# A triangular MLP at the end of a two-layer language tower: row statistics in two parts, and the normalisation shared by VectorE and ScalarE

## The chip, the cores and the metric

The kernel runs on one core of a Trainium2 chip. A core has TensorE (matrix products and transposes, called PE in the profile), VectorE (DVE), ScalarE (ACT), GpSimd (POOL) and SyncE (SP, which here only starts transfers). Each engine works through its own list of instructions in order and waits on counters (semaphores) that the others raise. The metric is the device time of one execution in microseconds (us); the lower the better.

## The reference, cut to what matters

The input is 64 sequences of 256 token ids. They go through an embedding, an attention layer, a mixture of experts, a state-space layer (Mamba-like) and a last part, with a layer norm ahead of each. Only the last part is touched. `h` is the sum so far, 64 x 256 rows of 128 numbers:

```
m = mean(h, axis=-1); v = var(h, axis=-1)
x = (h - m) / sqrt(v + 1e-5)
u = gelu(x @ tril(W1).T + b1)          # exact Gelu, W1 and W2 are 128 x 128
h = h + u @ tril(W2).T + b2
```

Rows are normalised one by one over their 128 numbers; the two products run over those 128 numbers too.

## The kernel before, in words

The 16,384 rows lie in SBUF as `h3`: 128 partitions, and 128 chunks (NCH) of 128 numbers. A sequence is two chunks (CH = 2). Two rolling loops matter here. `rolling` writes the first and last rounds of a loop out by hand and puts four rounds at a time into a hardware loop; within a round each engine does stages of several items, an item being one stage further on in each round (`valid(lag)` says that the stage of item k - lag has work).

**The sequence loop** (the state-space layer, 64 items, five stages of lag) ends with `h3` rows of sequence i being written on DVE (L1516, counter `k_fin`); two rounds later DVE takes `bn_stats` of them (L1478, counter `k_bn`), which gives six numbers for each chunk in `h3_bns`. Its last rounds, k = 64 to 68, have fewer and fewer stages. TensorE ends it with the output product of the last sequence (L892).

**Between the loops** DVE turns the 128 x 6 numbers of all chunks into mean and variance (L1526 to L1531, six instructions of 128 columns), ACT takes the square root (L1160, which needs the Sqrt table), and DVE the reciprocal (L1534).

**The last loop** (32 tiles, NT, of four chunks, TD, three stages of lag) is the MLP:

- DVE, round k: normalise tile k, four instructions of 128 x 128 (L1542, `(h - mean) * rstd`, written to `xn`, which has two buffers); then add tile k - 3's second product to `res` (L1550, from PSUM, written to `fin`, which has four buffers; counter `m_fin`).
- PE, round k: four transposes of tile k - 1 (L956, wait for `m_xn`); first product of tile k - 2 (L962); second product of tile k - 3 (L968).
- ACT, round k: copy the transposed tile k - 1 out of PSUM (L1167); Gelu with bias for tile k - 2 (L1171, which needs the Gelu table).
- POOL, round k: `res` of tile k = `h3` + b2 (L642, 128 x 512, four buffers; waits until `m_fin` shows that tile k - 4 is done).
- SP: store `fin`, 256 KB a tile.

TensorE and POOL begin this part only when `k_fin` shows 64 (all `h3` rows written); each other step waits for the data of the engine ahead of it. DVE's

Of the kernel before, what the change touches and what calls it, by code (L numbers as in the profile page):

```python
# [18 lines left out]
ALU = mybir.AluOpType  # L19
ACT = mybir.ActivationFunctionType  # L20
AX = mybir.AxisListType

P = 128
BANK = 512
EPS_LN = 1e-5
# [4 lines left out]
def lm_tower(nc, x, emb, attn_w, router_w, w1, b1, w2, b2, gamma, beta,  # L30
             W_in, conv_w, conv_b, A_log, dt_bias, Dskip, norm_w, W_out,
             tri_w1, tri_b1, tri_w2, tri_b2, out):
    B, T = x.shape
    V, D = emb.shape
# [13 lines left out]
    CH = T // P  # L48
    NCH = B * CH
# [9 lines left out]
    with ctx:  # L59
# [48 lines left out]
        half_pow = sb("half_pow", [P, 1])  # L108
        eps_ln = sb("eps_ln", [P, 1])
# [10 lines left out]
        tok_r = x_hi[0:B, 0, :]  # L120
        sel_r = x_hi[0:B, 1, 0:B]
        h3 = arena[:, :]
# [41 lines left out]
        stat = sb("stat", [P, 16])  # L164
# [78 lines left out]
        def rounded(name, shape):  # L243
# [43 lines left out]
        h3_bns = sb("h3_bns", [P, NCH, 6])  # L287
        TD = 4
        phase()
        NT = NCH // TD  # L290
        h3_s = take([P, 5, NCH])
        xn = take([P, 2, TD, D])
# [11 lines left out]

        names = """ld_att ld_w1 w1_cut ld_ffn ld_rout ld_h const_ok zero_ok tok_ld tok_r tok_b tok_used dchain e_var
            e_sd e_ln e_pe e_cp e_tanh e_exp e_cnt e_cnta e_den e_rden w_tr w_trc at_w at_num at_h at_c at_sq at_ss at_sd at_rs at_x at_t at_s r_lg r_gd r_ge row_st0 row_st1 x_mask x_cnt x_hot x_hit x_hotu x_slot ring0 ring1 ring2
            ring3 ld_d0 ld_d1 ld_d2 ld_d3 ga0 ga1 ga2 ga3 st0 st1 st2 st3 f_tr n_hi n_lo f_up f_relu f_dn f_xb n_sum n_bn
            n_var n_sd f_ug f_y g_ha n_rs g_x g_tx g_cx s_raw s_v s_e s_l s_dt f_st f_sdm m_xn m_xt m_xtc m_1 m_gel  # L310
# [3 lines left out]
        S = {n: sem(n) for n in names}  # L314

        class Chain:
# [8 lines left out]
            def link(self, ins):  # L325
                self.n += 1
                ins.then_inc(self.sem, 1)
                self.eng.wait_ge(self.sem, self.base + self.n)
# [23 lines left out]
        def wait_past(eng, name, value):  # L352

            if not (isinstance(value, int) and value <= 0):
                eng.wait_ge(S[name], value)
# [118 lines left out]
        def _(pool):  # L474
            g = nc.gpsimd
# [32 lines left out]
            for k in range(B // GA):  # L508
                q, s, c = k % 4, k % 2, k % 3
# [15 lines left out]
            for i in range(NX + 2):  # L525
# [5 lines left out]
                k = i - 2  # L531
# [103 lines left out]
            pool.wait_ge(S["k_fin"], B)  # L635
            def mlp_pool(m, r, valid):
                k = 4 * m + r
                if valid(0):
                    now = k - 3 if isinstance(k, int) else pool.snap(k - 3)
                    pool.wait_ge(S["k_fin"], B)  # L640
                    wait_past(pool, "m_fin", now)
                    g.tensor_tensor(res[:, r], h3[:, bass.ds(k * TD * P, TD * P)].rearrange("p (c d) -> p c d", d=D),  # L642
                                    trib2_bc[:, :].unsqueeze(1).to_broadcast([P, TD, D]), ALU.add).then_inc(S["m_res"], 1)
# [5 lines left out]
        def _(pe):  # L649
# [15 lines left out]
            for n in range(B // 2):  # L665
                wait_past(pe, "tok_used", n - 3)
                for b in range(2 * n, 2 * n + 2):
                    last = mm(bank[4 + n % 4][0:V, (b % 2) * T:(b % 2 + 1) * T], sel_r[:, b:b + 1].to_broadcast([B, V]), tok_r, start=True, stop=True)
                last.then_inc(S["tok_b"], 1)
                if n == 23:  # L670
                    pe.wait_ge(S["ld_rout"], 16 * N_ROUT)
                    for c in range(4):
                        last = t.transpose(bank[0][:, c * P:(c + 1) * P], win_rows[:, c, :], ident[:, :])
# [4 lines left out]
                    for c in range(DI // P):  # L678
                        last = t.transpose(bank[1][:, (2 + c) * P - 64:(3 + c) * P - 64], wout_rows[:, c * P:(c + 1) * P], ident[:, :])
# [18 lines left out]
            for k in range(B // GA + 5):  # L698
# [5 lines left out]
                if 0 <= k - 3 < B // GA:  # L704
                    pe.wait_ge(S["at_x"], k - 2)
                    wait_past(pe, "at_s", k - 4)
                    for j in range(GA):
                        last = t.transpose(bank[(3, 7)[(k - 3) % 2]][:, j * V:(j + 1) * V], xrows[:, (k - 3) % 4, j, :], ident[0:V, 0:V])
# [10 lines left out]
            for c in range(NTILE * TOPK // 4):  # L719
                pe.wait_ge(S["x_hot"], c + 1)  # L720
                for j in range(4):
                    q = 4 * c + j
                    last = mm(bank[4][:, 0:NSL], lo_hot[c % 2][:, j, :], hi_row[:, q % HOT, :],
                              start=(q == 0), stop=(q == NTILE * TOPK - 1))
# [224 lines left out]
            def mlp_pe(m, r, valid):  # L949
                k = 4 * m + r  # L950
                if valid(1):
                    q = (r - 1) % 2
                    pe.wait_ge(S["m_xn"], k)
                    wait_past(pe, "m_xtc", k - 2)
                    for c in range(TD):
                        last = t.transpose(bank[q][:, c * P:(c + 1) * P], xn[:, q, c, :], ident[:, :])  # L956
                    last.then_inc(S["m_xt"], 1)
                if valid(2):
                    q = r % 2
                    pe.wait_ge(S["m_xtc"], k - 1)  # L960
                    wait_past(pe, "m_gel", k - 3)
                    mm(bank[2 + q][:, :], tri1_T[:, :], xnT[:, q, :], start=True, stop=True).then_inc(S["m_1"], 1)  # L962
                if valid(3):
                    q = (r - 1) % 2
                    pe.wait_ge(S["m_gel"], k - 2)
                    wait_past(pe, "m_fin", k - 4)
                    for c in range(TD):
                        last = mm(bank[4 + q][:, c * P:(c + 1) * P], gel[:, q, c * P:(c + 1) * P], tri2_T[:, :], start=True, stop=True)  # L968
                    last.then_inc(S["m_2"], 1)
# [5 lines left out]
        def _(act):  # L975
            a = nc.scalar
# [180 lines left out]


            act.wait_ge(S["f_st"], 1)
            a.activation(h3_s[:, 3, :], h3_s[:, 2, :], ACT.Sqrt, bias=eps_ln[:, :], scale=1.0 / D).then_inc(S["f_sdm"], 1)  # L1160
            def mlp_act(m, r, valid):
                k = 4 * m + r
                if valid(1):
                    q = (r - 1) % 2
                    act.wait_ge(S["m_xt"], k)
                    wait_past(act, "m_1", k - 2)
                    a.copy(xnT[:, q, :], bank[q][:, :]).then_inc(S["m_xtc"], 1)  # L1167
                if valid(2):
                    act.wait_ge(S["m_1"], k - 1)
                    wait_past(act, "m_2", k - 3)  # L1170
                    a.activation(gel[:, r % 2, :], bank[2 + r % 2][:, :], ACT.Gelu, bias=trib1_col[:, :]).then_inc(S["m_gel"], 1)  # L1171
# [5 lines left out]
        def _(dve):  # L1177
# [242 lines left out]

            P_X, P_BC, Z, SEG, Y, TURN, SC, OUT = bank

            def step(m, r, valid):
                k = 4 * m + r
                if valid(2):
# [68 lines left out]
                if valid(2):  # L1494
                    i, s, q = k - 2, (r - 2) % 2, (r - 2) % 4
                    dve.wait_ge(S["k_yo"], i + 1)
                    dve.wait_ge(S["k_egx"], i + 1)
                    dve.wait_ge(S["k_ys"], i + 1)
                    for h in range(H):
                        part = y[:, s, 1, h * HD:(h + 1) * HD]  # L1500
                        last = v.scalar_tensor_tensor(out=part, in0=SC[:, DI + h * HD:DI + (h + 1) * HD], scalar=edge1[:, s, h:h + 1], in1=part,  # L1501
                                                      op0=ALU.mult, op1=ALU.add)
                    last.then_inc(S["k_yf"], 1)
                if valid(3):
                    i, s, q = k - 3, (r - 3) % 2, (r - 3) % 4
                    dve.wait_ge(S["k_pw"], 2 * i + 2)
                    wait_past(dve, "k_fin", i - 1)
                    v.reciprocal(rinv[:, s, 1, :], rinv[:, s, 0, :]).then_inc(S["k_rs"], 1)
                if valid(3):
# [5 lines left out]
                    for c in range(CH):  # L1515
# [5 lines left out]
            rolling(dve, step, B, 4, 5, 2)  # L1521


            dve.wait_ge(S["k_bn"], B)
            col = [h3_bns[:, :, c] for c in range(6)]
            v.tensor_tensor(h3_s[:, 0, :], col[1], col[4], ALU.add)  # L1526
            v.tensor_tensor(h3_s[:, 1, :], col[1], col[4], ALU.subtract)  # L1527
            link(v.tensor_tensor(h3_s[:, 2, :], col[2], col[5], ALU.add))  # L1528
            v.tensor_scalar(h3_s[:, 0, :], h3_s[:, 0, :], 0.5, None, ALU.mult)  # L1529
            link(v.tensor_tensor(h3_s[:, 3, :], h3_s[:, 1, :], h3_s[:, 1, :], ALU.mult))  # L1530
            v.scalar_tensor_tensor(out=h3_s[:, 2, :], in0=h3_s[:, 3, :], scalar=D / 4.0, in1=h3_s[:, 2, :],  # L1531
                                   op0=ALU.mult, op1=ALU.add).then_inc(S["f_st"], 1)
            dve.wait_ge(S["f_sdm"], 1)
            link(v.reciprocal(h3_s[:, 4, :], h3_s[:, 3, :]))  # L1534

            def mlp_dve(m, r, valid):
                k = 4 * m + r
                if valid(0):
                    wait_past(dve, "m_xt", k - 1)
                    for c in range(TD):  # L1540
                        n = TD * k + c
                        last = v.tensor_scalar(xn[:, r % 2, c, :], h3[:, bass.ds(n * P, P)], h3_s[:, 0, bass.ds(n, 1)], h3_s[:, 4, bass.ds(n, 1)],  # L1542
                                               ALU.subtract, ALU.mult)
                    last.then_inc(S["m_xn"], 1)
                if valid(3):
                    q = (r - 3) % 4
                    dve.wait_ge(S["m_2"], k - 2)
                    dve.wait_ge(S["m_res"], k - 2)
                    wait_past(dve, f"st{q}", 16 * (m + (r - 3 - q) // 4 + (NX + 3 - q) // 4))
                    v.tensor_tensor(fin[:, q], bank[4 + q % 2][:, :].rearrange("p (c d) -> p c d", d=D), res[:, q], ALU.add).then_inc(S["m_fin"], 1)  # L1550
# [28 lines left out]
```

## Time and profile before

| | us |
|---|---|
| median of three runs | 1151.42 (1149.4 to 1151.46) |
| the profiled execution | 1154.21 |
| its span, first to last instruction | 1152.4 |
| TensorE busy | 963.0 (84%) |
| DVE busy | 966.6 (84%) |
| POOL busy | 841.4 (73%) |
| ACT busy | 657.4 (57%) |

Busy times are of the whole span; the last loop and the stretch ahead of it fill the last hundred microseconds only. The granted clock of TensorE is a share of full speed (2.4 GHz): 1.00, or 0.50 for 1.2 GHz. Times in rows count from the span's start.

### The profile page before, as it was taken

The page shows a single profiled execution, that of the slowest core. Times are in us where ns is not written, and L with a number is a line of the kernel's source. Part 1 is how long each engine was busy: PE and PEld are TensorE (multiplying, and loading weights), DVE is VectorE, ACT ScalarE, POOL GpSimd, SP SyncE. Part 2 cuts the span into 40 slices and gives each one's busy share as a digit, 9 for nine tenths or more (in the row PEclk, how much of TensorE's full clock was granted, in tenths as well). Part 3 has the DMA queues.
Part 4 walks back from the last instruction along what each step waited for, and adds up shares of the span by engine and source line. Part 5 has one row for each costly group of instructions (what it writes and reads, how often), then busy time and mean ns, then how long its engine had stood idle before and what let it go on. Part 6 is the DMA issues. An engine that isn't in the chain of part 4 may idle for free. (4 is left out here: it accounts for less than half of the span.)

```text
span 1152.4 us, 27412 instructions
## 1 busy us (share of the span) xinstructions
PE 963.0 (84%) x6319; PEld 835.9 (73%) x6319; DVE 966.6 (84%) x2670; ACT 657.4 (57%) x1886; POOL 841.4 (73%) x1179
## 2 busy tenths in 40 slices
PE   7593579999511258999999999999999999995987
PEld 4253479999500057998999999999999999984665
DVE  7887737777577727999999999999999999997997
ACT  6451046555322216777777777777777777773444
POOL 5470157777377607999999999999999999994443
PEclk9999999999855559999999999999999999997999
DMA  8121099999534400000000000000000000000333
GB/s 230 35 86 36 34 334 327 328 345 312 182 113 129 132 15 15 20 19 18 18 20 18 18 18 18 18 18 18 18 18 18 18 18 18 18 15 3 87 96 109
DMA packets 85745, 95.31 MB, mean 83 GB/s; under 512 B 9346, under 2 KB 70700, under 8 KB 85708
## 3 DMA queue, kind: packets, MB, share of 16 engines
q1 hardware_dynamic: 80908, 85.05, 22.8%
q0 software_dynamic: 4800, 9.84, 3.7%
q8 instruction: 14, 0.23, 0.1%
q14 instruction: 23, 0.19, 0.0%
HBM read 25.37 MB, written 24.90 MB: 44 GB/s over the span
## 5 line engine op out<-in xcount | busy, mean ns | idle before, releaser
L1463 DVE SCALAR_TENSOR_TENSOR late<-bank,tap_col,late 128x255 f32<-128x255 f32 (+2 forms) x384 | 154.9, 474 | 0.0
L519 POOL DMA_INDIRECT early<-xd,slot_row x82 | 78.7, 960 | 69.3 <-DVE slot_row L1317 50.6
L1453 DVE SCALAR_TENSOR_TENSOR late<-bank,tap_col,late 128x255 f32<-128x255 f32 (+2 forms) x192 | 92.1, 480 | 13.3 <-ACT late L1107 8.7
L519 POOL DMA_INDIRECT early<-yd,pos_u x68 | 64.4, 947 | 30.4 <-issue 14.6
L600 POOL TENSOR_TENSOR late<-late 128x512 f32<-128x512 f32 x64 | 81.7, 1276 | 5.5 <-DVE late L1501 3.9
L772 PE MATMUL bank<-ident,early 128*128 128x128 f32 x34 | 15.6, 460 | 80.8 <-ACT xT L1046 66.2
L1023 ACT ACTIVATE early<-bank,up_w 128x256 f32<-128x256 f32 x164 | 68.7, 474 | 20.0 <-PE bank L737 20.0
L747 PE MATMUL bank<-down_w,early 128*128 128x128 f32 x656 | 80.1, 276 | 0.0
L642 POOL TENSOR_TENSOR late<-arena,trib_bc 128x512 f32<-128x512 f32 x32 | 42.2, 1322 | 51.8 <-DVE late L1550 48.2
L747 PEld LDWEIGHTS bank<-down_w,early 128*128 128x128 f32 x656 | 77.0, 193 | 0.0
L612 POOL TENSOR_TENSOR late<-late 128x512 f32<-128x512 f32 x64 | 66.7, 1043 | 8.1 <-DVE late L1430 5.1
L737 PE MATMUL bank<-x_hi,up_w 128*128 128x256 f32 x328 | 70.9, 298 | 1.9 <-DVE x_lo L1324 1.0
L1099 ACT ACTIVATE late<-bank,bias_col,tap_col 128x256 f32<-128x256 f32 x64 | 36.2, 566 | 63.1 <-PE bank L900 62.8
L772 PEld LDWEIGHTS bank<-ident,early 128*128 128x128 f32 x34 | 6.2, 182 | 90.1 <-issue 38.7
L941 PE MATMUL bank<-win_T,late 128*128 128x256 f32 x256 | 70.9, 400 | 0.0
L593 POOL TENSOR_SCALAR_AFFINE_SELECT late<-late 128x1024 f32<-128x1024 f32 x64 | 70.0, 1093 | 0.5 <-ACT late L1084 0.5
L853 PEld LDWEIGHTS bank<-late 128*128 128x128 f32 x512 | 67.1, 191 | 3.4
L1014 ACT CAST x_hi<-bank 128x256 fp32r<-128x256 f32 x41 | 15.3, 373 | 94.7 <-PE bank L757 93.7
L892 PE MATMUL bank<-wout_T,late 128*128 128x128 f32 x512 | 68.5, 277 | 0.6 <-ACT late L1069 0.6
L900 PE MATMUL bank<-late,win_T 128*128 128x256 f32 x256 | 66.9, 384 | 0.5 <-ACT late L1147 0.5
L566 POOL TENSOR_TENSOR late<-late,d_bc 128x512 f32<-128x512 f32 x64 | 66.8, 1044 | 0.0
L813 PE MATMUL bank<-late 128*128 128x64 f32 x512 | 64.4, 268 | 0.1
(293 smaller groups left out, 3449.2 us busy)
## 6 DMA issues: line engine op xcount, KB each, us to landing
up_w<-arena SPq DMA_DIRECT2D x41, 514.0 KB
down_w<-arena SPq DMA_DIRECT2D x41, 448.0 KB, 4.4
out<-late SPq DMA_DIRECT2D x32, 256.0 KB, 2.3
rows_r<-sd SPq DMA_DIRECT2D x64, 102.0 KB
yd<-early SPq DMA_DIRECT2D x41, 128.0 KB, 4.0
sd<-up_w SPq DMA_DIRECT2D x34, 128.0 KB
late<-late SPq DMA_DIRECT2D x64, 64.0 KB, 1.9
hd<-down_w SPq DMA_DIRECT2D x16, 136.0 KB
```

The source lines that it names most:

```text
L519: g.indirect_dma_start(out=dst, out_offset=None, in_=src, in_offset=bass.IndirectOffsetOnAxis(ap=rows, axis=0)).then_inc(S[sem], 16)
L593: g.affine_select(out=decay[:, s], in_=decay[:, s], compare_op=ALU.is_ge, fill=0.0, base=0, pattern=[[0, CH], [0, H], [1, P]], channel_mul ...
L600: g.tensor_tensor(gated, y[:, s], zs[:, s], ALU.mult).then_inc(S["k_gt"], 1)
L737: last = mm(u[:, f * N2:(f + 1) * N2], up_w[:, s, w + ft * P:w + (ft + 1) * P], rows[:, s % 2, :], start=(n == 0), stop=(n == 2))
L747: last = mm(bank[4 + s % 2][:, j * D:(j + 1) * D], hid[:, s % 2, ft, j * P:(j + 1) * P], down_w[:, s, ft * D:(ft + 1) * D], start=(ft == 0 ...
L853: last = mm(Y[:, 0 * DI + h * HD:0 * DI + (h + 1) * HD], decay[:, s, 0, h, :], xdt[:, 0, h * HD:(h + 1) * HD], start=True, stop=True)
L892: last = mm(OUT[:, c * D:(c + 1) * D], gT[:, n, c * P:(c + 1) * P], wout_T[:, n, :], start=(n == 0), stop=(n == 1))
L900: last = mm(P_X[:, c * T:(c + 1) * T], win_T[:, DI + c * P:DI + (c + 1) * P], xpos[:, s, :], start=True, stop=True)
L941: last = mm(Z[:, c * DI:(c + 1) * DI], xpos[:, s, c * P:(c + 1) * P], win_T[:, 0:DI], start=True, stop=True)
L1023: last = a.activation(hid[:, s % 2, ft, :], bank[2 * (s % 2) + hb][:, f * N2:(f + 1) * N2], ACT.Relu, bias=up_w[:, s, 2 * F + ft:2 * F + f ...
L1453: v.scalar_tensor_tensor(out=acc[:, s, 2, j:T], in0=P_BC[:, 0:T - j], scalar=tap_col[:, 2, TAPS - 1 - j:TAPS - j], in1=acc[:, s, 2, j:T], ...
L1463: v.scalar_tensor_tensor(out=acc[:, s, n, j:T], in0=P_X[:, n * T:(n + 1) * T - j], scalar=tap_col[:, n, TAPS - 1 - j:TAPS - j], in1=acc[:, ...
```

## The change

1. **Statistics in two parts.** `spread(a, b)` holds the six instructions for chunks a to b. For chunks 0 to 123 it runs in round k = 66 of the sequence loop, on DVE, between the work of other stages; `inverse(a, b)` (reciprocal, and a new product, -mean * rstd) follows after the loop. Chunks 124 to 127 (the last two sequences) have their `spread` in round 1 of the last loop and their `inverse` in round 3; their square root is taken on POOL, as a power of 0.5, in POOL's round 2.
2. **Normalisation shared.** DVE does two of the four chunks of a tile, ACT the other two, as `Identity(scale * h + bias)` with scale = rstd and bias = -mean * rstd, each read per partition. ACT does so first thing in its round. TensorE waits for both (`m_xn`, and the new `m_xa`).
3. **Gelu table early.** After the Sqrt ACT runs a Gelu on one column, into an unused place.

```
+ def spread(a, b):                              # DVE
+     dve.wait_ge(S["k_bn"], b // CH)
+     ... (six instructions on columns a to b) ...then_inc(S["f_st"], 1)
+ def inverse(a, b):
+     link(v.reciprocal(h3_s[:, 4, part], h3_s[:, 3, part]))
+     v.scalar_tensor_tensor(out=h3_s[:, 1, part], in0=h3_s[:, 0, part], scalar=-1.0, in1=h3_s[:, 4, part],
+                            op0=ALU.mult, op1=ALU.mult).then_inc(S["f_nb"], 1)
  def step(m, r, valid):                         # DVE, sequence loop, ahead of stage valid(3)
+     if isinstance(k, int) and k == B + 2:
+         spread(0, NCH - 2 * CH)
...
- (six instructions on all columns)
  dve.wait_ge(S["f_sdm"], 1)
- link(v.reciprocal(h3_s[:, 4, :], h3_s[:, 3, :]))
+ inverse(0, NCH - 2 * CH)
  def mlp_dve(m, r, valid):
          wait_past(dve, "m_xt", k - 1)
-         for c in range(TD):
+         for c in range(TD // 2):
...
+     if isinstance(k, int) and k == 3:
+         dve.wait_ge(S["f_sdm"], 2)
+         inverse(NCH - 2 * CH, NCH)
+     if isinstance(k, int) and k == 1:
+         spread(NCH - 2 * CH, NCH)
+         dve.wait_ge(S["f_st"], 2)
+         v.tensor_scalar(h3_s[:, 2, 124:128], ..., 1.0 / D, EPS_LN, ALU.mult, ALU.add).then_inc(S["f_tail"], 1)

  def mlp_pool(m, r, valid):                     # POOL, ahead of its stage valid(0)
+     if isinstance(k, int) and k == 2:
+         pool.wait_ge(S["f_tail"], 1)
+         g.tensor_tensor(h3_s[:, 3, 124:128], h3_s[:, 2, 124:128], half_pow, ALU.pow).then_inc(S["f_sdm"], 1)

  def mlp_pe(m, r, valid):                       # TensorE, ahead of the transposes
      pe.wait_ge(S["m_xn"], k)
+     pe.wait_ge(S["m_xa"], k)

  act.wait_ge(S["f_st"], 1)                      # ACT
- a.activation(h3_s[:, 3, :], h3_s[:, 2, :], ACT.Sqrt, ...)
+ a.activation(h3_s[:, 3, 0:124], h3_s[:, 2, 0:124], ACT.Sqrt, ...)
+ a.activation(stat[:, 12:13], eps_ln[:, :], ACT.Gelu)
  def mlp_act(m, r, valid):
+     if valid(0):
+         act.wait_ge(S["f_nb"], 1 if isinstance(k, int) else 2)
+         wait_past(act, "m_xt", k - 1)
+         for c in range(TD // 2, TD):
+             n = TD * k + c
+             last = a.activation(xn[:, r % 2, c, :], h3[:, bass.ds(n * P, P)], ACT.Identity,
+                                 bias=h3_s[:, 1, bass.ds(n, 1)], scale=h3_s[:, 4, bass.ds(n, 1)])
+         last.then_inc(S["m_xa"], 1)
```

## Rows read from the trace of the kernel before

**Rows 1.** The chain that ended last, 1080 us to the end, shares by line.

```profile
by line: POOL late L642 31.9%; DVE late L1542 26.2%; DVE late L1550 17.5%; issue 7.4%; PE bank L968 3.9%; DVEq L1542 3.6%; PE bank L962 2.4%; POOLq L642 1.5%; PE bank L956 0.9%; POOLq L355 0.5%; DVEq L1548 0.2%
```

**Rows 2.** Timeline, one tile of the last loop: start, duration, engine, line, [idle before].

```profile
1073.76 0.69 DVE L1550 TENSOR_TENSOR late<-bank,late 128x512 f32<-128x512 f32 x1
1073.89 0.66 PE L956 MATMUL bank<-ident,late 128*128 128x128 f32 x4 [0.17 <-DVE late L1542]
1074.37 2.15 DVE L1542 TENSOR_SCALAR late<-arena,late 128x128 f32 x4
1074.39 1.02 PE L962 MATMUL bank<-late,tri_T 128*128 128x512 f32 x2
1074.59 0.59 ACT L1167 COPY late<-bank 128x512 f32<-128x512 f32 x1 [1.03 <-PE bank L956]
1074.65 1.27 POOL L642 TENSOR_TENSOR late<-arena,trib_bc 128x512 f32<-128x512 f32 x1 [1.15 <-DVE late L1550]
1075.25 1.05 PE L968 MATMUL bank<-tri_T,late 128*128 128x128 f32 x8
1075.45 0.69 ACT L1171 ACTIVATE late<-bank,trib_col 128x512 f32<-128x512 f32 x1 [0.28 <-PE bank L962]
...
1076.58 0.66 PE L956 MATMUL bank<-ident,late 128*128 128x128 f32 x4 [0.27 <-DVE late L1542]
```

**Rows 3.** Timeline of DVE alone, 1074.9 to 1075.5 us: the second of those four.

```profile
1074.62 1.38 DVE L1542 TENSOR_SCALAR late<-arena,late 128x128 f32 x1
```

**Rows 4.** Line 1542 from 1050 us: duration in ns, least/median/most.

```profile
L1542 DVE TENSOR_SCALAR late<-arena,late x128: 331/336/1385, 1060.2 to 1143.2; 128x128 f32 x112, 128x128 f32<-128x128 f32 x16
```

**Rows 5.** Timeline between the two loops.

```profile
1048.18 0.69 POOL L582 TENSOR_TENSOR late<-late,half_pow 128x2 f32<-128x2 f32 x1
...
1049.84 1.28 ACT L1160 ACT_TABLE_LOAD   x1
...
1051.97 0.61 DVE L1516 SCALAR_TENSOR_TENSOR arena<-bank,late 128x128 f32<-128x128 f32 x2 [2.63 <-PE bank L892]
...
1052.73 5.37 POOL L642 TENSOR_TENSOR late<-arena,trib_bc 128x512 f32<-128x512 f32 x4 [3.59 <-DVE arena L1516]
1053.40 0.83 DVE L1526 TENSOR_TENSOR late<-h_bns 128x128 f32<-128x128 f32 x1
...
1058.42 0.29 DVE L1531 SCALAR_TENSOR_TENSOR late<-late 128x128 f32<-128x128 f32 x1
...
1059.18 0.95 DVE L1534 RECIPROCAL late<-late 128x128 f32<-128x128 f32 x1 [0.47 <-ACT late L1160]
...
1061.43 2.05 PE L956 MATMUL bank<-ident,late 128*128 128x128 f32 x8 [9.55 <-DVE late L1542]
...
1064.12 1.28 ACT L1171 ACT_TABLE_LOAD   x1
...
1067.41 1.05 PE L968 MATMUL bank<-tri_T,late 128*128 128x128 f32 x8
...
1068.30 0.60 PE L956 MATMUL bank<-ident,late 128*128 128x128 f32 x4
...
1068.50 0.69 DVE L1550 TENSOR_TENSOR late<-bank,late 128x512 f32<-128x512 f32 x1 [3.81 <-PE bank L968]
```

**Rows 6.** One stretch: length, five engines' busy us (instructions), PE clock, DMA, GB/s.

```profile
1066.20:1067.40 1.20, 1.20 (x2) 0.39 (x2) 0.00 (x0) 0.54 (x1) 0.00 (x0) 0.59 0.00 0
```

**Rows 7.** ACT by line and shape, whole span: count, busy us, mean ns, idle before.

```profile
L1099 ACT ACTIVATE late<-bank,bias_col,tap_col 128x256 f32<-128x256 f32 x64 | 36.2, 566 | 63.1 <-PE bank L900 62.8
...
L996 ACT ACTIVATE xT<-xT,counts 68x128 f32<-68x128 f32 x64 | 20.3, 391 | 13.5 <-DVE counts L1205 12.6 <-PE bank L702 0.9
...
L1118 ACT ACT_TABLE_LOAD x1 | 1.3, 1283 | 0.0
```

**Rows 8.** The semaphore waits of the wait helper (L355), TensorE's sequencer: least/median/most ns.

```profile
L355 PEldq EVENT_SEMAPHORE  x717: 51/51/2222, 42.3 to 1146.7; - x180
```

**Rows 9.** Timeline of the end: the add of tile 29, the last with a full round.

```profile
1145.99 0.69 DVE L1550 TENSOR_TENSOR late<-bank,late 128x512 f32<-128x512 f32 x1 [1.78 <-PE bank L968]
```

More of the change, by code:

```diff
@@ L296, in lm_tower @@
         fin = take([P, 4, TD, D])
-        names = """ld_att ld_w1 w1_cut ld_ffn ld_rout ld_h const_ok zero_ok tok_ld tok_r tok_b tok_used dchain e_var
+        names = """m_xa f_nb f_tail f_pw ld_att ld_w1 w1_cut ld_ffn ld_rout ld_h const_ok zero_ok tok_ld tok_r tok_b tok_used dchain e_var
             e_sd e_ln e_pe e_cp e_tanh e_exp e_cnt e_cnta e_den e_rden w_tr w_trc at_w at_num at_h at_c at_sq at_ss at_sd at_rs at_x at_t at_s r_lg r_gd r_ge row_st0 row_st1 x_mask x_cnt x_hot x_hit x_hotu x_slot ring0 ring1 ring2
@@ L637, in mlp_pool @@
                 k = 4 * m + r
+                if isinstance(k, int) and k == 2:
+                    pool.wait_ge(S["f_tail"], 1)
+                    g.tensor_tensor(h3_s[:, 3, NCH - 2 * CH:NCH], h3_s[:, 2, NCH - 2 * CH:NCH], half_pow[:, :].to_broadcast([P, 2 * CH]),
+                                    ALU.pow).then_inc(S["f_sdm"], 1)
                 if valid(0):
@@ L1159, in _ @@
             act.wait_ge(S["f_st"], 1)
-            a.activation(h3_s[:, 3, :], h3_s[:, 2, :], ACT.Sqrt, bias=eps_ln[:, :], scale=1.0 / D).then_inc(S["f_sdm"], 1)
+            a.activation(h3_s[:, 3, 0:NCH - 2 * CH], h3_s[:, 2, 0:NCH - 2 * CH], ACT.Sqrt, bias=eps_ln[:, :], scale=1.0 / D).then_inc(S["f_sdm"], 1)
+            a.activation(stat[:, 12:13], eps_ln[:, :], ACT.Gelu)
             def mlp_act(m, r, valid):
                 k = 4 * m + r
+                if valid(0):
[3 more added lines that the diff above has]
+                        n = TD * k + c
+                        last = a.activation(xn[:, r % 2, c, :], h3[:, bass.ds(n * P, P)], ACT.Identity, bias=h3_s[:, 1, bass.ds(n, 1)],
+                                            scale=h3_s[:, 4, bass.ds(n, 1)])
+                    last.then_inc(S["m_xa"], 1)
                 if valid(1):
@@ L1421, in _ @@
             P_X, P_BC, Z, SEG, Y, TURN, SC, OUT = bank
+            def spread(a, b):
+                dve.wait_ge(S["k_bn"], b // CH)
+                part = slice(a, b)
+                col = [h3_bns[:, part, c] for c in range(6)]
+                v.tensor_tensor(h3_s[:, 0, part], col[1], col[4], ALU.add)
+                v.tensor_tensor(h3_s[:, 1, part], col[1], col[4], ALU.subtract)
+                link(v.tensor_tensor(h3_s[:, 2, part], col[2], col[5], ALU.add))
+                v.tensor_scalar(h3_s[:, 0, part], h3_s[:, 0, part], 0.5, None, ALU.mult)
+                link(v.tensor_tensor(h3_s[:, 3, part], h3_s[:, 1, part], h3_s[:, 1, part], ALU.mult))
+                v.scalar_tensor_tensor(out=h3_s[:, 2, part], in0=h3_s[:, 3, part], scalar=D / 4.0, in1=h3_s[:, 2, part],
+                                       op0=ALU.mult, op1=ALU.add).then_inc(S["f_st"], 1)
+            def inverse(a, b):
+                part = slice(a, b)
+                link(v.reciprocal(h3_s[:, 4, part], h3_s[:, 3, part]))
+                v.scalar_tensor_tensor(out=h3_s[:, 1, part], in0=h3_s[:, 0, part], scalar=-1.0, in1=h3_s[:, 4, part],
+                                       op0=ALU.mult, op1=ALU.mult).then_inc(S["f_nb"], 1)
             def step(m, r, valid):
@@ L1521, in _ @@
             rolling(dve, step, B, 4, 5, 2)
[L1524 to L1532, printed above, removed]
             dve.wait_ge(S["f_sdm"], 1)
-            link(v.reciprocal(h3_s[:, 4, :], h3_s[:, 3, :]))
+            inverse(0, NCH - 2 * CH)
             def mlp_dve(m, r, valid):
@@ L1544, in mlp_dve @@
                     last.then_inc(S["m_xn"], 1)
+                if isinstance(k, int) and k == 3:
[4 more added lines that the diff above has]
+                    dve.wait_ge(S["f_st"], 2)
+                    v.tensor_scalar(h3_s[:, 2, NCH - 2 * CH:NCH], h3_s[:, 2, NCH - 2 * CH:NCH], 1.0 / D, EPS_LN, ALU.mult, ALU.add).then_inc(S["f_tail"], 1)
                 if valid(3):
```

## The prediction, made before the changed kernel was run

> **What bounds the kernel now.** I read the chain that ended last first, for the last hundred microseconds. The reader should see that more than four fifths of it is three things: POOL's add, DVE's normalisation and DVE's final add; TensorE's lines hold 7% [rows 1]. So the last loop is set by DVE and POOL together. The timeline of one tile shows how. DVE's final add ends at 1074.45 and frees a buffer; POOL's add starts 0.20 later and runs 1.27; DVE's second normalisation, issued at 1074.62, lasts 1.38 and ends at 1076.00, 0.08 after POOL's add ended [rows 2, 3]. The median of that instruction is 0.336, the worst 1.385 [rows 4]: in a tile one of the four is held up for the length of POOL's add. TensorE sat idle 0.17 and 0.27 ahead of its transposes, for DVE [rows 2]. From the first final add (1068.50) to that of tile 29 (1145.99) the loop takes 77.49 us for 29 tiles, 2.67 us a tile [rows 5, 9].
>
> The second place is the stretch ahead of it. TensorE does nothing for 9.55 us before the first transposes at 1061.43 [rows 5]. In that time DVE works off its statistics, and the two-input instructions wait for POOL, which is doing its first four adds (5.37 us, 1.34 each). Then TensorE starts at half clock: in the stretch up to 1067.40 the mean granted clock is 0.59, so it rose to full in the last 0.2 us of it, 5.8 us after the first transposes [rows 6]. With that, tile 0's final add comes 7.07 us after them.
>
> **The change, part by part.**
>
> *Normalisation shared.* DVE loses two instructions a tile, TensorE gains a wait (0.05 [rows 8]), ACT gains two Identity of 128 x 128. What they cost on ACT no row shows. An ACT instruction from SBUF with one scalar read per partition, 128 columns, takes 0.39; one from PSUM with two such scalars, 256 columns, takes 0.57 [rows 7]. The new one has two scalars and 128 columns, so it lies between; I take the middle, 0.48. ACT then has 2 x 0.48 + 0.59 + 0.69 = 2.24 us a tile [rows 2], without any overlap.
>
> What is late next? I take three candidates.
> - TensorE alone: from transposes to first product 0.50, to second product 0.86 [rows 2], from there to the next transposes, when nothing holds them, 0.89 [rows 5], and 0.05 for the new wait: 2.30.
> - DVE alone: from final add to the end of the blocked normalisation 1074.62 + 1.38 - 1073.76 = 2.24, with the blocked one now the last of two.
> - The round trip between both. `xn` has two buffers, so the final add of tile k - 3 is followed by normalisation of tile k + 1, which TensorE wants two rounds after the product that the add waited for. Its length: second product to add 0.04 (1068.46 to 1068.50 [rows 5]), add 0.69, to the end of the blocked normalisation 1.55 (1074.45 to 1076.00 [rows 2, 3]), to the transposes 0.06 (1076.52 to 1076.58 [rows 2]), the new wait 0.05, transposes to the end of the second product 0.50 + 0.86 + 1.05 = 2.41. Sum 4.80 for two rounds: 2.40 a tile.
>
> The longest is the round trip, 2.40. It holds as long as POOL's add blocks the second normalisation; POOL starts on the final add's counter as before, so it does in most tiles. 29 x 2.40 = 69.6 against 77.5: **7.9 us less**. If the second normalisation gets through ahead of POOL, TensorE's 2.30 is left: 66.7, 10.8 less.
>
> On this one step a rule can be held against the rows. The Trainium skill, "SBUF — State Buffer", section "Who interferes with whom", says that issue order decides which of DVE and GpSimd is blocked. By it DVE's instruction, recorded 0.03 ahead of POOL's, would have gone through, and the loop would go by TensorE's 2.30. The row disagrees: that instruction lasted 1.38 [rows 3]; I follow the row.
>
> A second rule speaks against moving the work at all. The Trainium skill, "ScalarE: Activation LUTs", section "Rules for kernel authors", tells one to do adds and multiplies on VectorE, not ScalarE, as VectorE is the faster per element. The rows agree on the price (0.48 taken against 0.336) and would make a loss of it only where ACT has no room; that case is a rival below.
>
> The last three rounds (add of tile 29 on) have no normalisation: unchanged.
>
> *Statistics early.* `spread` for 124 chunks: six instructions like L1531, 0.29 each [rows 5], 1.75 us, or 2.4 if POOL's power instruction (0.69) holds one. It goes in front of the last sequence's reciprocal and `h3` add; DVE sat idle 2.63 us right before that add, waiting for TensorE's product [rows 5], so nothing waits for it. Without that cover it would cost its 1.75. ACT's Sqrt follows its table load, which ends at 1051.12 [rows 5], and is done before DVE is free at 1053.40 (where L1526 starts now).
>
> From 1053.40 the new order is: reciprocal, 0.95 x 124/128 = 0.92, to 1054.32, or to 1055.0 if POOL's first add (to 1054.07) holds it. Then the product for the bias, two inputs from SBUF as L1526 to L1531 have: L1526 took 0.83 there beside POOL's add, L1531 0.29 after it. POOL now stops after two adds (1052.73 + 2.69 = 1055.42), because its third waits for the tail's statistics. So the product ends at about 1055.6; 1054.6 if it is not held. ACT's two Identity end 0.9 later (2 x 0.48, less a little overlap), DVE's two sooner. First transposes at 1056.5 instead of 1061.43: **4.9 us less**; 5.9 with the product not held, 4.7 with 0.57 for an Identity.
>
> The rest of the statistics (four chunks) fits beside: DVE does it between tiles 1 and 2, some 1.2 us (seven short instructions with their handshakes), while TensorE is still in the first transposes; POOL's power instruction (0.69 as for L582) and adds 2 and 3 (2.69) then end near 1061.5, before the first final add at about 1063.6, which needs add 0 only. Without that cover they would cost up to 3.4.
>
> From the first transposes to the first final add I keep 7.07, as TensorE starts from half clock again. Bounds: with the clock back at once it would be shorter by up to half of 5.8, 2.9; a rise that comes up to 4 us later costs 2.
>
> *Gelu table early.* The load (1.28) now stands at 1064.12 [rows 5], between copies; TensorE's first products at half clock run past it and the second product starts only at 1067.41. I cost its removal at nothing. Moved ahead, it ends at about 1052.9, under DVE's work.
>
> **Sum.** 4.9 + 7.9 = 12.8. The profiled execution's span goes from 1152.4 to 1139.6 and its time from 1154.21 to 1141.4. It was 2.8 above the median of the runs; less 12.8 from that median, 1151.42, is **1138.6**.
>
> **The rivals.**
> 1. *TensorE becomes the bound* (2.30 a tile): the second normalisation gets in before POOL. For it: DVE has one normalisation less in the way, and the records are 0.03 apart. Against: that row. 4.9 + 10.8 = 15.7: 1135.7.
> 2. *ACT becomes the bound.* With Identity at 0.57 it has 2.42 a tile; with the 0.28 that it waits for TensorE ahead of each Gelu [rows 2] on top, 2.70, no better than 2.67. Against: the copy and the Gelu are needed over a microsecond after they end, so such waits should overlap. Only the head is won: 1146.5.
> 3. *The head brings nothing*, through a clock that rises late or a start that waits for the bias product: 7.9 only, 1143.5.
> 4. *Slower: table loads in the loop.* If Identity and Gelu were not in one table set, ACT would load at each change, 1.28 [rows 7]: with one load a tile 3.52 us on ACT, 29 x 0.85 = 24.6 more, less 4.9: 1171; with two 1208. It decides from 0.6 us of extra ACT work a tile (2.24 + 0.6 = 2.84, which eats the head's 4.9). Against: Identity (L1099) runs between Tanh and Exp in the sequence loop, and the one load on ACT's rows there stands once, not 64 times [rows 7]; copies run between Gelus without one [rows 2].
>
> **How the numbers follow.** Forecast 0.45, rival 1 0.25, rival 2 0.12, rival 3 0.12, rival 4 0.04; 0.02 for no change at all. Faster by over 0.2% (2.3 us, about what a measurement of this kernel can tell from none) holds the first four: 0.94, less 0.02 for ends of them that fail: 0.92. Same 0.03, slower 0.05. The range goes from rival 1 with the clock back early (1135.7 - 2.9 = 1132.8) to 1146, just short of rival 2, and leaves out that and rival 4. The forecast's own range is 1136 to 1141.
>
> **What would show it.** First transposes at about 1056.5; the first final add 7 us after; final adds 2.40 apart, with one normalisation of two still near 1.38 and TensorE still waiting some 0.1 for DVE. Spacing of 2.30 and no long normalisation: rival 1. ACT busy without gaps: rival 2. A table load inside the last loop: rival 4. Most likely to make me wrong is the spacing: POOL's start against DVE's second instruction is a matter of 0.03 us, and the half-clock start is a bound, not a known price.

## The result, and the profile after

The changed kernel took 1138.74 us (median of four, 1137.5 to 1139.73) against 1150.41 for the kernel before beside it: ratio 0.9894, 95% interval 0.9874 to 0.9913. In a second comparison the ratio was again 0.9894 (0.9879 to 0.9908). The forecast was 1138.6.

A total hides where the time went, so I cut the last part of each profiled execution at four events: the end of the last write of `h3`, the first transposes, the first final add, and the final add of tile 29. What lies before the first of these is left out: it differs by 4 us between two profiles of the changed kernel alone (the last write of `h3` ended at 1051.25 in one and at 1055.25 in the other).

| us, from one profiled execution each | before | after |
|---|---|---|
| last `h3` write to first transposes | 8.85 | 3.82 |
| first transposes to first final add | 7.07 | 6.99 |
| final add of tile 0 to that of tile 29 (a tile) | 77.49 (2.672) | 69.49 (2.396) |
| from there to the end | 6.43 | 6.43 |
| sum | 99.84 | 86.73 |

The stretch between the loops after the change, as start, duration, engine and line; it answers to [rows 5]. L1552 is the last `h3` write, L1453 the reciprocal, L1454 the bias product, L1174 the Identity, L961 the transposes, L1584 the final add.

```profile
1050.64 0.61 DVE L1552 SCALAR_TENSOR_TENSOR arena<-bank,late 128x128 f32<-128x128 f32 x2 [0.57 <-DVE late L1544]
...
1051.39 2.48 POOL L646 TENSOR_TENSOR late<-arena,trib_bc 128x512 f32<-128x512 f32 x2 [2.70 <-DVE arena L1552]
1051.94 0.91 DVE L1453 RECIPROCAL late<-late 128x124 f32<-128x124 f32 x1
...
1052.89 1.13 DVE L1454 SCALAR_TENSOR_TENSOR late<-late 128x124 f32<-128x124 f32 x1
1053.94 1.10 DVE L1569 TENSOR_SCALAR late<-arena,late 128x128 f32<-128x128 f32 x4
1054.05 1.65 ACT L1174 ACTIVATE late<-arena,late 128x128 f32<-128x128 f32 x4 [1.56 <-DVE late L1454]
...
1055.07 1.94 PE L961 MATMUL bank<-ident,late 128*128 128x128 f32 x8 [4.53 <-DVE late L1569]
...
1056.02 1.02 POOL L640 TENSOR_TENSOR late<-late,half_pow 128x4 f32<-128x4 f32 x1 [2.14 <-DVE late L1578]
...
1062.06 0.69 DVE L1584 TENSOR_TENSOR late<-bank,late 128x512 f32<-128x512 f32 x1 [2.18 <-PE bank L973]
```

The reciprocal (one input) ran under POOL's adds at its own length: it took 0.91 in a later run too (e8_all), where no add runs beside it. The product (two inputs) did not: it took 1.13, against 0.29 in e8_all, and ended at 1054.02, 0.15 after POOL's second add. The first transposes follow 1.05 later. TensorE's wait has gone from 9.55 to 4.53; the row puts it down to DVE, but ACT's second Identity ended later (1054.93) than DVE's second normalisation (1054.53). The early statistics held nothing up: DVE still sat idle ahead of the last `h3` write, 0.57 in the first row (TensorE's product for it ended at 1050.54) and 2.21 in a second profile.

Two tiles of the loop after the change, which answer to [rows 2, 3]: the final add (L1584), the two normalisations (L1569), POOL's add (L646), the transposes (L961).

```profile
1076.45 0.69 DVE L1584 TENSOR_TENSOR late<-bank,late 128x512 f32<-128x512 f32 x1 [0.35 <-PE bank L973]
...
1077.06 1.63 DVE L1569 TENSOR_SCALAR late<-arena,late 128x128 f32 x2
...
1077.34 1.27 POOL L646 TENSOR_TENSOR late<-arena,trib_bc 128x512 f32<-128x512 f32 x1 [1.33 <-DVE late L1584]
...
1078.64 0.69 DVE L1584 TENSOR_TENSOR late<-bank,late 128x512 f32<-128x512 f32 x1
1078.74 0.42 PEld L961 LDWEIGHTS bank<-ident,late 128*128 128x128 f32 x4 [0.33 <-DVE late L1569]
...
1079.25 0.59 DVE L1569 TENSOR_SCALAR late<-arena,late 128x128 f32 x2
...
1079.59 1.38 POOL L646 TENSOR_TENSOR late<-arena,trib_bc 128x512 f32<-128x512 f32 x1 [0.98 <-DVE late L1584]
...
1080.99 0.60 PE L961 MATMUL bank<-ident,late 128*128 128x128 f32 x4
...
1081.29 0.69 DVE L1584 TENSOR_TENSOR late<-bank,late 128x512 f32<-128x512 f32 x1 [1.45 <-PE bank L973]
```

In the first tile the pair of normalisations takes 1.63 and ends 0.08 after POOL's add; TensorE's weight load for the transposes waits 0.33 for it. In the second tile both start ahead of POOL (0.59), and TensorE does not wait. In tiles 4 to 31, three of four are held like the first. What a held tile costs shows up one add later: the transposes that waited until 1078.74 put off the second product and with it the add at 1081.29. Final adds come 2.19 and 2.65 apart, 4.84 for two, as a round trip over two rounds would have it.

The chain of waits of the changed kernel, 1068 us to the end, by line, against [rows 1]:

```profile
by line: DVE late L1569 25.1%; PE bank L973 22.1%; PE bank L967 19.0%; PE bank L961 12.8%; issue 8.7%; DVEq L1569 3.9%; DVE late L1584 2.5%; DVEq L346 1.0%; DVEq L355 0.9%
```

POOL is off the list, TensorE's three lines are on it with 54%, and DVE's normalisation is still the largest. Its line in ns (least/median/most) over the whole part, and ACT's Identity (count, busy us, mean ns):

```profile
L1569 DVE TENSOR_SCALAR late<-arena,late x64: 330/344/1399, 1053.9 to 1127.7; 128x128 f32 x56, 128x128 f32<-128x128 f32 x8
```

```profile
L1174 ACT ACTIVATE late<-arena,late 128x128 f32 x56 | 24.4, 483 | 0.1
```

The most, 1399, is as it was in [rows 4]: the change took away the normalisations that stood behind the held one, and left the hold itself in place.

### The profile page after: what moved, and what is told of

Its sections match the earlier page's. It is cut to its first block and busy times, and to the rows that moved or that the text cites. A ratio compares the mean times of both kernels' runs of the same rounds, so it can differ in the third digit from the quotient of the medians.

```text
span 1138.0 us, 27434 instructions
## 1 busy us (share of the span) xinstructions
PE 962.4 (85%) x6319; PEld 838.3 (74%) x6319; DVE 944.2 (83%) x2616; ACT 681.0 (60%) x1951; POOL 842.7 (74%) x1180
## 5 line engine op out<-in xcount | busy, mean ns | idle before, releaser
L646 POOL TENSOR_TENSOR late<-arena,trib_bc 128x512 f32<-128x512 f32 x32 | 41.6, 1303 | 35.7 <-DVE late L1584 33.0
```

## The experiments

All times are beside the kernel before on the same chip, in three groups (before: 1152.23, then 1151.63 for the e9, e3, e7 and e8 kernels, then 1150.93 for e10). In the first group the changed kernel ran again:

> The changed kernel again, beside the others on one chip. About 1138.7 us, 11.5 to 13 us under the kernel before; final adds 2.40 us apart on average, in alternating gaps of about 2.2 and 2.6; first transposes 3.8 us after the last row of h3 is written.

Measured: 1139.74, and the same terms (the rows of the table, in order) but one: 3.83, **5.66**, 69.48 (2.396), 6.45. The start was 1.3 us shorter than in the first profile of the same code.

**Each half of the change alone.** Without the sharing:

```
-                for c in range(TD // 2):          # DVE
+                for c in range(TD):
-            (ACT's Identity stage, TensorE's wait for m_xa, the bias product)
```

> Sharing undone (DVE normalises all four chunks, no Identity on ACT, no product for the bias); statistics early and Gelu table early stay. Forecast's theory (head and loop add up): loop back at 2.67 us a tile, 29 x 0.27 = 7.9 us slower than the changed kernel, so about 1146.5; head as in the changed kernel, first transposes 3.5 to 4 us after the last row of h3. Rival (the loop is faster only because it starts with full buffers or because of the order of the head): loop between 2.4 and 2.5 and less than 4 us slower.

Measured: 1147.38, ratio 0.9955 (0.9938 to 0.9973). Terms 3.62, 6.77, 77.77 (2.682), 6.44: the loop is back at 2.68, the head is kept.

With the sharing alone:

```
-                if isinstance(k, int) and k == B + 2:
-                    spread(0, NCH - 2 * CH)
...
+            spread(0, NCH)
             dve.wait_ge(S["f_sdm"], 1)
-            inverse(0, NCH - 2 * CH)
+            inverse(0, NCH)
```

> Sharing alone: statistics of all chunks after the sequence loop as before (Sqrt on ACT for all columns, no power on POOL, four adds of POOL in a row), Gelu table early stays. Forecast's theory: loop 2.40 as in the changed kernel, first transposes 8.9 to 9.3 us after the last row of h3 instead of 3.8: 5 to 5.5 us slower than the changed kernel, about 1144. Rival (the head's gain is given back while TensorE runs at half clock): less than 2.5 us slower.

Measured: 1145.93, ratio 0.9953 (0.9939 to 0.9967). Terms 8.99, 7.31, 69.50 (2.397), 6.43: the loop is kept, the head is back. It is 6.2 slower than the changed kernel, a little more than expected; the head accounts for 5.2 (8.99 against 3.83), and its start was 7.31 where the changed kernel beside it had 5.66. The two halves are worth 0.45% and 0.47% alone and 1.06% together: they add up within their intervals.

**What holds the loop.** POOL's add waits for DVE to be out of the way:

```
                     wait_past(pool, "m_fin", now)
+                    if not isinstance(k, int):
+                        pool.wait_ge(S["m_xn"], k + 1)
```

> In the hardware loop POOL's add waits in addition until both of DVE's normalisations of that tile are done, so it can't hold up the second one; nothing else changes. Round-trip theory: all normalisations of the hardware loop about 0.34 us, the round trip is 4.80 - 1.05 = 3.75 for two rounds and no longer binds, TensorE is the bound with 2.20 to 2.30 us a tile, 3 to 5.5 us faster than the changed kernel, 1133 to 1136. Rival (TensorE with its added wait is already the bound at 2.40, and the wait for DVE is its own slack): spacing stays 2.40, same time. Second rival (POOL's later add makes the final add wait for res): spacing above 2.40, slower.

Measured: 1133.36, ratio 0.9845 (0.983 to 0.9859), 6.4 under the changed kernel beside it. Terms 3.82, 5.65, 63.47 (**2.189**), 6.43. Its normalisations, and its chain of waits from 1062 us to the last of the loop:

```profile
L1571 DVE TENSOR_SCALAR late<-arena,late x55: 335/341/348, 1062.0 to 1120.9; 128x128 f32 x55
```

```profile
by line: PE bank L975 40.9%; PE bank L969 37.3%; PE bank L963 18.0%; DVE late L1586 1.0%; issue 0.0%
```

None of 55 normalisations is over 0.348, and the chain is TensorE's alone. The round-trip theory stands; "TensorE is already the bound at 2.40" and "the final add will wait for `res`" fall.

Then the question that this raises: was DVE's amount of work ever the bound? The same wait, without the sharing:

> As e1_no_sharing (DVE normalises all four chunks), but in the hardware loop POOL's add waits until they are done. Theory that POOL's add in DVE's way, not the amount of DVE's work, made the loop slow: DVE has 0.69 + 4 x 0.26 = 1.73 us a tile of its own, the round trip is 4.27 to 4.6 for two rounds, so the loop runs at 2.2 to 2.35 us a tile and the kernel at 1133.5 to 1138, as fast as with sharing or faster. Rival (DVE's four instructions a tile were the bound, and sharing them was the gain): the loop stays at 2.6 to 2.7 and the kernel at about 1147.

Measured: 1135.28, ratio 0.9864 (0.9849 to 0.988). Terms 3.62, 7.27, 66.94 (2.308), 6.44. With all four normalisations on DVE the loop runs at 2.31, faster than the changed kernel with two. The rival, that the four instructions held the loop at 2.67, falls. But the four are not free: e4_pool_after, with two, runs at 2.19. The rows show where the 0.12 is, the last normalisation of a tile and the weight load of its transposes, in e4_pool_after and then here:

```profile
1085.58 0.60 DVE L1571 TENSOR_SCALAR late<-arena,late 128x128 f32 x2
...
1086.86 0.47 PEld L963 LDWEIGHTS bank<-ident,late 128*128 128x128 f32 x4
```

```profile
1086.89 1.37 DVE L1560 TENSOR_SCALAR late<-arena,late 128x128 f32 x4
...
1088.32 0.42 PEld L962 LDWEIGHTS bank<-ident,late 128*128 128x128 f32 x4
```

With two, the load starts 0.68 after DVE is done (0.31 to 0.68 in tiles 5 to 31); with four, 0.06 (0.05 to 0.13). So TensorE still follows DVE at 2.31. From the end of one second product (1086.11) over the add, these four normalisations and the transposes to the end of the second product two rounds on (1090.73) it is 4.62, twice 2.31: the round trip again, only shorter.

And the same two lines put into the kernel before, with nothing else changed:

> The kernel before, unchanged but for POOL's add in the hardware loop, which waits until DVE's four normalisations of that tile are done. If the parts add up: first transposes 8.85 us after the last row of h3 as before, loop 2.31 us a tile as in e9_pool_after_no_sharing instead of 2.67: 10.5 us less, 1140 to 1142 us, nearly what the whole change brings. Rival (it is faster only with statistics done early, as then DVE starts the loop with a lead): under 5 us less.

Measured: 1138.77, ratio 0.9902 (0.9879 to 0.9925), a little better than expected, and as good as the whole change within the intervals. Terms 8.84, 6.18, 66.91 (2.307), 6.44: the loop is 10.6 shorter, as expected, and the start 0.9. The whole change takes 13.0 off loop and head. Its normalisation and its chain from 1066 to 1130 us:

```profile
L1544 DVE TENSOR_SCALAR late<-arena,late x128: 333/336/764, 1056.4 to 1127.9; 128x128 f32 x112, 128x128 f32<-128x128 f32 x16
```

```profile
by line: PE bank L970 37.9%; PE bank L964 37.6%; PE bank L958 24.5%
```

The most has fallen from 1385 to 764. What is left of the hold is on the first of the four: in tiles 8 to 23 it takes 0.50 to 0.75 against 0.34 for the others, and ends 0.08 to 0.09 after POOL's add for the tile before. The profile's chain puts all the time down to TensorE, yet here too the transposes' weight load starts 0.05 to 0.13 after DVE's last normalisation, in every tile from 5 on. So 2.31 and not 2.19 is the round trip over DVE's four normalisations, as in the run before; the chain does not show it, as the second product is still running when the load starts.

**The start.** Without the early Gelu:

```
-            a.activation(stat[:, 12:13], eps_ln[:, :], ACT.Gelu)
```

> The changed kernel without the early Gelu: the table is loaded at the first Gelu of a tile. Forecast's theory (TensorE at half clock hides it): from the first transposes to the first final add 5.7 to 7.0 us as in the changed kernel, no difference in time. Rival (ACT now has the Identity to do as well and has no room for the load): the first final add 0.7 to 1.3 us later.

Measured: 1138.05, ratio 0.9885 (0.987 to 0.99). Terms 3.83, 6.74, 69.50, 6.43. The start lies between the changed kernel's two, 5.66 and 6.99, and so does the delay of the clock: it rose to full some 5.1 after the first transposes (mean granted clock 0.57 from 1058.00 to 1059.00, 0.50 ahead of that and 1.00 after it), against 2.9 and 5.6 there. That leaves nothing that shows for the load. It stands where it stood before, between the copies and the first Gelu; L967 is the first product:

```profile
1055.53 2.08 PE L967 MATMUL bank<-late,tri_T 128*128 128x512 f32 x2
...
1056.75 1.28 ACT L1184 ACT_TABLE_LOAD   x1
1058.04 0.69 ACT L1184 ACTIVATE late<-bank,trib_col 128x512 f32<-128x512 f32 x1
```

The Gelu came some 0.4 after the end of the first product, but the second product started only at 1059.42.

With TensorE kept busy between the loops:

```
             pe.wait_ge(S["k_fin"], B)
+            for n in range(4):
+                mm(bank[6][:, :], tri1_T[:, :], h3[:, 0:BANK], start=True, stop=True)
```

> The changed kernel with four products of 512 columns into an unused bank on TensorE between the two loops (about 3.5 us of its 3.8 us of idle time; the result is used nowhere). Theory that the half clock sets the start: clock 1.00 at the first transposes, and 4.5 to 5 us from them to the first final add instead of 5.7 to 7.0, so 1 to 2.5 us faster than the changed kernel, with the first transposes no later. Rival (the chain over ACT sets the start): not under 5.5 us.

Measured: 1138.45, ratio 0.9889 (0.9874 to 0.9904). Terms 3.83, **4.65**, 69.50, 6.44. The idle products (L954), the transposes of the first two tiles (L963), the first final add (L1586), and the granted clock around them (sixth column after the length):

```profile
1051.77 3.70 PE L954 MATMUL bank<-arena,tri_T 128*128 128x512 f32 x8 [0.76 <-DVE arena L1554]
...
1055.55 1.40 PE L963 MATMUL bank<-ident,late 128*128 128x128 f32 x8
...
1060.20 0.69 DVE L1586 TENSOR_TENSOR late<-bank,late 128x512 f32<-128x512 f32 x1 [1.40 <-PE bank L975]
```

```profile
1055.00:1056.00 1.00, 0.92 (x6) 0.42 (x4) 0.96 (x8) 1.00 (x4) 0.00 (x0) 1.00 0.00 0
1056.00:1057.00 1.00, 0.85 (x7) 0.57 (x6) 0.85 (x6) 0.97 (x3) 0.51 (x1) 1.00 0.00 0
```

Eight transposes take 1.40 at full clock against 1.94, and the start is 1.0 to 2.3 shorter than in the two profiles of the changed kernel. The profile shows it; in the total it is too small to be told from nothing (0.9889 against 0.9894).

Everything together, with POOL's first two adds behind the tail's power instruction as well:

```
-                if isinstance(k, int) and k == 2:
+                if isinstance(k, int) and k == 0:
                     pool.wait_ge(S["f_tail"], 1)
```

> Sharing as in the change, POOL's add after the normalisations in the hardware loop, POOL's first two adds after the tail's power instruction, and three idle products on TensorE. If the parts add up: first transposes about 2.9 us after the last row of h3 instead of 3.8, first final add 4.5 to 5 us later, 2.19 us a tile: 1130 to 1132 us. If the half-clock start isn't avoided: 1132 to 1133.

Measured: **1131.53**, ratio 0.9833 (0.9819 to 0.9846), the best of all. Terms 2.98, 4.66, 63.98 (2.206), 6.43, sum 78.05: 21.8 under the kernel before by the profile, 20.1 by the medians. Its first transposes came 0.84 earlier than the changed kernel's, as no add of POOL stood in the way of the bias product. Against e4_pool_after (0.9845) the intervals overlap; the gain over it, 1.3 by the sums of the terms, is told by the profile alone.

## Why the prediction came out right, and which of its steps were off

**The loop.** The forecast was a round trip of 4.80 for two tiles. Measured: gaps of 2.19 and 2.65, 4.84, and 2.396 a tile on average over 29, 8.0 less in all against 7.9 forecast. Term by term, from the second product that ends at 1076.41 to the one that ends at 1081.15: 0.04, the add 0.69, to the end of the held normalisation 1.55, to the transposes 0.05, and 2.41 to the end, 4.74; the new wait doesn't show. That it is this round trip, and that POOL's add is what makes it long, was argued from the rows then and is shown now by taking the hold away: 2.19 and no long normalisation.

**The issue-order rule.** The Trainium skill, "SBUF — State Buffer", section "Who interferes with whom", says that whoever issues first gets the shared ports. By it, read from the starts of the records, the loop would have run at TensorE's rate. It did not: the held instruction is still recorded ahead of POOL's (the second of the pair at 1077.06 starts at 1077.31 and ends 0.08 after POOL's add at 1077.34). So not to follow it was right for the forecast. Whether the rule itself fails here is not shown: the rows give the records' starts, not when each took the ports.

The same section of the Trainium skill's "SBUF — State Buffer" says that a DVE instruction with two inputs from SBUF contends with a GpSimd one that reads SBUF, and that one with a single input, outside the two-port modes, doesn't. The rows agree: 1.13 against 0.29 for the product, 0.91 with and without POOL for the reciprocal.

**TensorE's own 2.30** was the term that was mis-sized. It is 2.19 (e4_pool_after): the 0.05 for the new wait doesn't show, and transposes to first product takes 0.44 rather than 0.50 when nothing holds the weight loads. So rival 1 would have given 1132.5, not 1135.7: 4.9 + 29 x 0.483 = 18.9 under 1151.42. It did not set the time here.

**ACT's share.** 0.48 was taken for an Identity, from the middle between 0.39 and 0.57; it is 0.483. ACT has room, so rival 2 did not come. The Trainium skill, "ScalarE: Activation LUTs", section "Rules for kernel authors", tells one to do adds and multiplies on VectorE. To break that rule did no harm here: e2_only_sharing gains 0.47%. With POOL's add out of the way, keeping the work on DVE (e9_pool_after_no_sharing) does as well as the changed kernel, and sharing it takes the loop from 2.31 to 2.19.

**Table loads.** No load in the loop: Identity and Gelu go together, and rival 4 is out.

**The head.** 4.9 forecast, 5.03 measured (8.85 to 3.82). In its parts: the product ended 2.77 after the last `h3` write where 3.02 was worked out (POOL's two adds took 2.48, not 2.69), the two Identity and the handshake 1.05 instead of 0.9. The power instruction on four columns took 1.02 against 0.69 taken from the two-column one; it is off the path, as was said.

**The start.** It was kept at 7.07, with 2.9 shorter as a bound. It was 6.99 in one profile and 5.66 in the next. So this term is not a constant of the kernel, and the agreement of the total within 0.2 us is luck in part: the forecast took 12.8 off 1151.42, while the medians differ by 11.7 (from 1150.41) and the sums of the terms by 13.1. Rival 3, a head that brings nothing, is out: e1_no_sharing keeps the head and gains 0.45%.

**The early Gelu** was costed at nothing and is worth nothing that shows (e3_no_early_gelu).

What the prediction did not see is how little of the change was needed. It named POOL's add in DVE's way as the hold and then went on with the sharing as given. Two lines that move the add, in the kernel before, bring most of what the whole change does: 0.98% against 1.06%, which the intervals do not tell apart, and 10.6 of 13.0 us in loop and head by the profile.

## What to carry to other kernels

When one instruction of a group takes four times the median, ask what held it before asking how to shorten the group: here moving the other engine's add by one wait (its result had three rounds to spare) was worth 0.98%, sharing the group between two engines 0.47%, and both with the early statistics 1.55%. Where buffers of two make a chain over two rounds, add up the chain and not only each engine's own work; gaps that alternate, as 2.2 and 2.6 here, can be its sign. A chain of waits that names one engine alone doesn't clear the others: at 2.31 and at 2.19 it named TensorE, and only the time from DVE's last normalisation to the weight load told the two apart. Cut a short last part at its own events, since total times of this kernel can't tell a microsecond.

## What the runs showed of the hardware

The clock came back at very different delays after TensorE resumed. In the changed kernel's first profile it rose some 5.6 us after the first transposes (1055.07; mean granted clock 0.68 in the stretch below), in the second profile of the same code 2.9 us after (1059.08; it was 0.51 up to 1062.00 and 1.00 from there). The first had ended the sequence loop at full clock (1.00 from 1049.40 to 1050.60), the second at half (0.50 from 1052.00 to 1054.00).

```profile
1060.20:1060.90 0.70, 0.70 (x2) 0.31 (x1) 0.00 (x0) 0.67 (x2) 0.00 (x0) 0.68 0.00 0
```

```profile
1061.00:1062.00 1.00, 1.00 (x3) 0.48 (x3) 0.94 (x1) 1.00 (x3) 1.00 (x2) 0.51 0.00 0
1062.00:1063.00 1.00, 1.00 (x7) 0.69 (x6) 1.00 (x2) 0.49 (x2) 1.00 (x2) 1.00 0.00 0
```

Which normalisations POOL's add holds goes by hundredths of a us. In tiles 4 to 31 of the changed kernel's first profile, DVE's second normalisation was held in 21 and ended 0.08 to 0.09 after POOL's add. In 14 of these its record starts 0.02 to 0.05 ahead of POOL's, in 7 it starts 0.22 to 0.24 behind. The 7 that were not held start 0.08 to 0.09 ahead.

Over all runs with an idle stretch ahead of the first transposes the start took 5.65 to 7.31 us, and 4.65 and 4.66 in the two with idle products. GpSimd's power instruction is dear for its size: 0.69 for 128 x 2 [rows 5], 1.02 for 128 x 4, where a whole add of 128 x 512 takes 1.27.
